# Attention probabilities as two fp16 parts: half of the key tiles by another route to V's product

## The chip, the cores and the metric

The kernel runs on one core of one Trainium2 chip. The metric is the time of one execution on the device, in microseconds (us); lower is better. The engines are PE (TensorE: the matrix products, with PEld its weight loads), DVE (VectorE), ACT (ScalarE), POOL (GpSimd) and SP (SyncE, which here only issues DMAs).

## The reference

One layer over 2048 tokens of width 128: attention, then a mixture of eight experts. All is fp32. The part that matters here:

```python
h = layernorm(x)                                  # (1, 2048, 128)
Q, K, V = h @ Wq.T + bq, h @ Wk.T + bk, h @ Wv.T + bv   # 16 heads of 8
scores = einsum('bhqd,bhkd->bhqk', Q, K) / sqrt(8)
scores = conv1d(scores over keys, conv_w (16, 16, 3), padding 1) + conv_b   # mixes the heads
weights = softmax(scores, axis=-1)
x = x + layernorm(einsum('bhqk,bhkd->bqhd', weights, V).reshape(...) @ Wo.T + bo)
x = x + layernorm(mixture_of_experts(layernorm(x)))   # Sinkhorn gates, top 2 of 8
```

## The kernel before, in words

There are three blocks with a barrier between them: `prologue` (layer norm, Q, K, V), `attention` and `experts`. The change touches the first two.

**Keys.** The convolution over keys is moved into the keys: for head g, POOL multiplies K, shifted by 0, 1 and 2 tokens, by a column of taps and adds the three (lines 428 to 433, on `acc` and `tap`, 128 x 2048 fp32). So each head has keys that span all 128 channels. They are kept as two fp16 parts, `kc_hi` (L445) and `kc_lo` = keys - `kc_hi` (L446), and the queries as `q_hi` and `q_lo`; a score is three fp16 products (L499 to L501).

**Maxima.** The shift of the softmax is found one head ahead, from the high parts alone. The keys of the first and second half of the tokens are added (`pair_sum`, L436) and subtracted (`pair_dif`, L437). For 128 queries, PE multiplies with both (L457, two matmuls each), ACT writes the absolute value of the difference (L564, 128 x 1024) and DVE adds the two and takes the row's maximum (L623): |a - b| + (a + b) is twice the larger one. Sixteen such steps, G, make a head. `MAX_AT` says at which score tile of the head before each is issued: the difference at tile s, the sum at s + 2, DVE's maximum at s + 3. Head h issues the last fourteen steps of head h + 1, then the first two of head h + 2 (at s = 56 and 60). Head 0 must make 18 of them and does so by three extra steps, at s = 22, 38 and 54. Every fourth maximum ACT writes four columns of `negmax` (L582), and SP sends them through DRAM into a row that is spread over all partitions (`shift`, L377 and L381).

**A head.** Each head is 64 score tiles s = 4 x (key tile) + (query chunk), 16 key tiles of 128 keys by 4 chunks of 512 queries. PE writes the tile into one of three PSUM banks; DVE adds the shift row and writes `probs` (L636), a ring of four key tiles; ACT takes the exponential of two tiles at once, in place (L598). At s = 11, 19, ..., 59, and at s = 3 of the next head, PE multiplies two whole key tiles with V (L513): the weight is V's 8 columns with a column of ones for the softmax's sum, padded to 32 (`vpad`), and the four query chunks use the four 32-column tiles of the array. This product is fp32. At s = 5 of the next head DVE transposes the result and copies it into `U` (L642, L644).

**Orders.** Every engine runs an order written out by hand, and waits on semaphores that count steps. PE's order within a score tile is: score, then a maximum product if one is due, then V's product if one is due. POOL's order is one head's keys after another, each step waiting for the one before; it makes the keys of head g while head g - 1 runs, and waits for a head's end before it writes the high and low parts.

Of the kernel before, what the change touches and what calls it, by code (L numbers as in the profile page):

```python
# [24 lines left out]
ACT = mybir.ActivationFunctionType  # L25
ALU = mybir.AluOpType
# [37 lines left out]
PV_STEP = 2  # L64
PVS = NT // PV_STEP
# [3 lines left out]
MAX_CATCH_UP = (5, 9, 13)  # L69
MAX_AT = {(h, kt * NC): (h + 1) * NT + kt + MAX_LEAD for h in range(1, H - 1) for kt in range(NT) if h < H - 2 or kt < NT - MAX_LEAD}  # L70
MAX_AT |= {(0, s): NT + i for i, s in enumerate(sorted([kt * NC for kt in range(1, NT)] + [kt * NC + 2 for kt in MAX_CATCH_UP]))}
# [10 lines left out]
POOL_STEPS = ["taps", "tap0", "tap1", "sum1", "tap2", "sum2", "pair_sum", "pair_dif", "bias", "khi", "klo", "values"]  # L82


def pool_count(head, step):

    return (head - 1) * len(POOL_STEPS) + POOL_STEPS.index(step) + 1

# [14 lines left out]
def build(nc, query, Wq, bq, Wk, bk, Wv, bv, Wo, bo, conv_w, conv_b, gate_W, W_gate, W_up, W_down, out):  # L103
# [13 lines left out]
    with top:  # L117
# [3 lines left out]
            ident=sb("ident", [P, P]), identb=sb("identb", [P, P], BF16),  # L121
# [8 lines left out]
        with ExitStack() as mid:  # L130
# [7 lines left out]
                kc_hi=sb("kc_hi", [P, 2, S], F16), kc_lo=sb("kc_lo", [P, 2, S], F16),  # L138
                vpad=sb("vpad", [P, 2, NT, VW]), cb=sb("cb", [P, 2, 2]),

                kc_scratch=sb("kc_scratch", [P, 2 * S]),
                pair_sum=sb("pair_sum", [P, 2, S // 2], F16), pair_dif=sb("pair_dif", [P, 2, S // 2], F16),
# [4 lines left out]
            with ExitStack() as ctx:  # L147
                shift_rows = nc.dram_tensor("shift_rows", (H, S), BF16, kind="Internal").ap()
                attention(nc, *alloc(ctx), keep, attn, W_gate, W_up, W_down, shift_rows)
# [4 lines left out]
def prologue(nc, sb, ps, sem, keep, attn, query, Wq, bq, Wk, bk, Wv, bv, Wo, bo, conv_w, conv_b,  # L154
             gate_W):

    ident, identb, onesf, x = (keep[n] for n in ("ident", "identb", "onesf", "x"))
    q_hi, q_lo, kT, V = (attn[n] for n in ("q_hi", "q_lo", "kT", "V"))
    taps_all, cb_all, vpad, cb = (attn[n] for n in ("taps_all", "cb_all", "vpad", "cb"))
    kc_hi, kc_lo, pair_sum, pair_dif = (attn[n] for n in ("kc_hi", "kc_lo", "pair_sum", "pair_dif"))  # L160
# [19 lines left out]
    q_done, q_ready, q_lo_ready = sem("q_done"), sem("q_ready"), sem("q_lo_ready")  # L180
# [4 lines left out]
    with nc.Block() as block:  # L185
        @block.sync
        def _(sp):
# [13 lines left out]
            sp.dma_start(cb[:, 0, 0:1], conv_b[0:1].partition_broadcast(P)).then_inc(taps_in, 16)  # L201
# [5 lines left out]
        def _(pool):  # L207
            nc.gpsimd.memset(ident[:, :], 0.0).then_inc(const_step, 1)
            nc.gpsimd.memset(vpad[:, :, :, :], 0.0).then_inc(const_step, 1)
            pool.wait_ge(const_step, 2)  # L210
# [4 lines left out]
            nc.gpsimd.memset(vpad[:, :, :, DH:DH + 1], 1.0).then_inc(consts_ready, 1)  # L215
# [4 lines left out]
            for c in range(NC):  # L220
                cols = slice(c * BANK, (c + 1) * BANK)
                pool.wait_ge(q_ready, 2 * (c + 1))
                nc.gpsimd.tensor_tensor(q_lo[:, cols], q32[:, cols], q_hi[:, cols], ALU.subtract).then_inc(q_lo_ready, 1)

        @block.scalar
        def _(act):
# [25 lines left out]
            for c in range(NC):  # L252
                act.wait_ge(v_done, c + 1)
                nc.scalar.activation(V[:, c * TPC:(c + 1) * TPC, :], v_bank[c][:, :].rearrange("p (t c) -> p t c", t=TPC),
                                     ACT.Copy).then_inc(v_ready, 1)

        @block.vector
        def _(dve):
# [8 lines left out]
            dve.wait_ge(consts_ready, 1)  # L267
            nc.vector.tensor_copy(identb[:, :], ident[:, :])
# [14 lines left out]
            dve.wait_ge(taps_in, 16 * (DH + 2))  # L283

            nc.vector.tensor_scalar(cb_all[:, 1, :], cb_all[:, 0, :], -SQD, None, ALU.mult)
            nc.vector.tensor_scalar(cb[:, 0, 1:2], cb[:, 0, 0:1], -SQD, None, ALU.mult)
# [7 lines left out]
            nc.vector.tensor_tensor(pair_sum[:, 0, :], acc[:, 0:S // 2], acc[:, S // 2:S], ALU.add)  # L294
            nc.vector.tensor_tensor(pair_dif[:, 0, :], acc[:, 0:S // 2], acc[:, S // 2:S], ALU.subtract)
# [28 lines left out]
def attention(nc, sb, ps, sem, keep, attn, W_gate, W_up, W_down, shift_rows):  # L324


    ident, identb, U = (keep[n] for n in ("ident", "identb", "U"))
    q_hi, q_lo, kT, V = (attn[n] for n in ("q_hi", "q_lo", "kT", "V"))
    taps_all, cb_all, vpad, cb = (attn[n] for n in ("taps_all", "cb_all", "vpad", "cb"))
    kc_hi, kc_lo, pair_sum, pair_dif = (attn[n] for n in ("kc_hi", "kc_lo", "pair_sum", "pair_dif"))  # L330
# [5 lines left out]
    taps = sb("taps", [P, KS])  # L336
    mx, negmax = sb("mx", [P, 2, NT]), sb("negmax", [P, NT], BF16)
    shift = sb("shift", [P, 2, NC, BANK], BF16)
# [4 lines left out]

    first_ready, first_values_ready, pool_step = sem("first_ready"), sem("first_values_ready"), sem("pool_step")
# [3 lines left out]
    pv_done, pv_copied, oT_step = sem("pv_done"), sem("pv_copied"), sem("oT_step")  # L348
    negmax_out, shift_in = sem("negmax_out"), [[sem(f"shift_in{par}{c}") for c in range(NC)] for par in range(2)]
    raw_in = [sem("raw_even_in"), sem("raw_odd_in")]  # L350
# [15 lines left out]
    def prep_bank(n):  # L366

        return max_ps[:, n % NC, :].rearrange("p (j c) -> p j c", j=FT)

    with nc.Block() as block:  # L370
# [35 lines left out]
        def _(pool):  # L406

            nc.gpsimd.tensor_scalar(kc_hi[:, 0, :], acc, 1.0, 0.0, ALU.mult, ALU.add).then_inc(first_ready, 1)
            pool.wait_ge(first_ready, 1)
            nc.gpsimd.tensor_tensor(kc_lo[:, 0, :], acc, kc_hi[:, 0, :], ALU.subtract).then_inc(first_ready, 1)  # L410
            pool.wait_ge(first_ready, 2)

            def first_values():
# [4 lines left out]
                nc.gpsimd.tensor_copy(vpad[:, 0, :, 0:DH], V[:, :, 0:DH]).then_inc(first_values_ready, 1)  # L418
                pool.wait_ge(first_values_ready, 2)

            for g in range(1, H):
                def step(ins, name):
                    ins.then_inc(pool_step, 1)
# [753 lines left out]
```

## Time and profile before

| | us |
|---|---|
| median of 3 runs (1542.67 to 1543.81) | 1543.65 |
| the profiled execution | 1542.89 |
| its span, first to last instruction | 1541.0 |
| PE busy | 1460.8 (95%) |
| DVE busy | 1205.0 (78%) |
| ACT busy | 1048.9 (68%) |
| POOL busy | 568.3 (37%) |
| mean granted clock of PE | 0.983 |

The busy shares are means over stages with different limits: the prologue ends at 33 us, attention at about 1217, the experts take the rest. PE's busy time counts pipelined matmuls whose ends are modelled, so two neighbours overlap: what one costs is read from start to start. "Idle before" is the time in which the engine stood still just ahead of an instruction, with the instruction that ended it.

### The profile page before, as it was taken

To read this page: it belongs to the slowest core of one execution; us is meant where nothing else is said; L and a number is where in the kernel's file an instruction comes from. 1 tells how busy PE (TensorE), PEld (TensorE's weight loads), DVE (VectorE), ACT (ScalarE), POOL (GpSimd) and SP (SyncE) were. 2 spreads that over 40 slices of the span, in tenths; PEclk is the share of its full clock that TensorE was granted. 3 is DMA by queue.
4 is the path that set the end of the run, shared out by engine and by line. 5 is a ranking of instruction groups with operands and counts; after the bars stand their busy time and mean duration, and the time that the engine had idled before them with its cause. 6 is when DMAs were issued, how large, how long until landed. Compare 5 with 4: busy or idle time off the path is not lost. (4 is left out here: it accounts for less than half of the span.)

```text
span 1541.0 us, 23953 instructions
## 1 busy us (share of the span) xinstructions
PE 1460.8 (95%) x8765; PEld 656.0 (43%) x8765; DVE 1205.0 (78%) x2209; ACT 1048.9 (68%) x1202; POOL 568.3 (37%) x338
## 2 busy tenths in 40 slices
PE   5889999999999999999999999999999669899997
PEld 3333334333434333433433333433345346556655
DVE  5777888888888888888888888888888778855464
ACT  4766777777777777777777777777767455465564
POOL 4932433426060606243341606061000015455654
PEclk9999999999999999999999999999999869999999
DMA  1000010000000100001110000010303000000000
GB/s 38 1 8 7 8 8 8 11 8 8 8 8 8 11 8 8 8 8 8 9 10 8 8 8 8 8 11 8 62 10 108 1 1 1 2 8 1 6 7 7
DMA packets 25334, 18.08 MB, mean 12 GB/s; under 512 B 12680, under 2 KB 21136, under 8 KB 25232
## 3 DMA queue, kind: packets, MB, share of 16 engines
q1 hardware_dynamic: 25232, 16.76, 7.9%
q8 instruction: 60, 0.98, 0.3%
q14 instruction: 42, 0.34, 0.1%
HBM read 15.64 MB, written 1.11 MB: 11 GB/s over the span
## 5 line engine op out<-in xcount | busy, mean ns | idle before, releaser
L636 DVE TENSOR_TENSOR probs<-score_pv_ps,shift 128x512 f32<-128x512 f32 x1024 | 666.2, 686 | 199.7 <-PE score_pv_ps L501 196.2
L598 ACT ACTIVATE probs<-probs,cb 128x1024 f32<-128x1024 f32 x512 | 587.5, 1147 | 196.7 <-DVE probs L636 193.4
L499 PE MATMUL score_pv_ps<-q_hi,kc_hi 128*128 128x512 f16 x1024 | 390.6, 381 | 6.6 <-ACT shift L569 4.2
L500 PE MATMUL score_pv_ps<-q_lo,kc_hi 128*128 128x512 f16 x1024 | 389.1, 380 | 0.0
L501 PE MATMUL score_pv_ps<-q_hi,kc_lo 128*128 128x512 f16 x1024 | 389.1, 380 | 0.0
L564 ACT ACTIVATE dif_abs<-max_ps 128x1024 f32<-128x1024 f32 x248 | 251.6, 1014 | 120.9 <-PE max_ps L457 119.3
L623 DVE CUSTOM_DVE_ANT_0 dif_abs<-max_ps,dif_abs 128x1024 f32<-128x1024 f32 x248 | 301.2, 1215 | 0.8 <-ACT dif_abs L564 0.8
L513 PE MATMUL score_pv_ps<-probs,vpad 128*32 128x512 f32 x2048 | 247.9, 602 | 2.0 <-ACT probs L598 2.0
L442 POOL COPY cb<-cb_all 128x2 f32<-128x2 f32 x15 | 2.8, 185 | 626.7 <-ACT probs L598 626.6
L499 PEld LDWEIGHTS score_pv_ps<-q_hi,kc_hi 128*128 128x128 f16 x1024 | 99.8, 97 | 233.5 <-DVE probs L636 140.1
L756 POOL TENSOR_TENSOR a_lo<-a,a_hi 128x512 f16<-128x512 f32 x128 | 147.9, 1161 | 124.7 <-ACT a_hi L819 117.6
L457 PE MATMUL max_ps<-pair_sum,q_hi 128*128 128x512 f16 x496 | 148.8, 382 | 8.2 <-DVE mx L623 7.5
L968 DVE SCALAR_TENSOR_TENSOR a<-sg,ebank 128x512 f32<-128x512 f32 x128 | 86.2, 683 | 87.2 <-ACT sg L812 87.1
L501 PEld LDWEIGHTS score_pv_ps<-q_hi,kc_lo 128*128 128x128 f16 x1024 | 100.4, 98 | 121.5 <-issue 1.1
L457 PE MATMUL max_ps<-pair_dif,q_hi 128*128 128x512 f16 x496 | 148.5, 381 | 0.4
L500 PEld LDWEIGHTS score_pv_ps<-q_lo,kc_hi 128*128 128x128 f16 x1024 | 100.4, 98 | 89.1 <-issue 1.1
L433 POOL TENSOR_TENSOR kc_scratch<-kc_scratch 128x2048 f32<-128x2048 f32 x30 | 136.8, 4561 | 2.5
L812 ACT ACTIVATE sg<-ebank 128x512 f32<-128x512 f32 x128 | 76.0, 595 | 79.3 <-PE ebank L1113 79.0
L513 PEld LDWEIGHTS score_pv_ps<-probs,vpad 128*32 128x32 f32 x2048 | 53.6, 109 | 133.6 <-issue 130.7
L819 ACT ACTIVATE a_hi<-a 128x512 f16<-128x512 f32 x128 | 79.9, 624 | 32.7 <-DVE a L968 32.3
L1130 PE MATMUL ebank<-wdT_hi,a_hi 128*128 128x128 f16 x512 | 87.6, 219 | 0.9 <-POOL a_lo L756 0.9
L1131 PE MATMUL ebank<-wdT_lo,a_hi 128*128 128x128 f16 x512 | 87.6, 219 | 0.0
(194 smaller groups left out, 1435.0 us busy)
## 6 DMA issues: line engine op xcount, KB each, us to landing
shift<-shift_rows SPq DMA_DIRECT2D x60, 128.0 KB, 4.2
kc_scratch<-L_ffn_W_down SPq DMA_DIRECT2D x2, 1024.0 KB, 5.3
x<-L_attn_query SPq DMA_DIRECT2D x4, 256.0 KB, 4.1
out<-x SPq DMA_DIRECT2D x4, 256.0 KB, 2.4
shift_rows<-negmax SPq DMA_DIRECT2D x60, 1.0 KB, 3.0
taps_all<-L_attn_conv_w SPq DMA_DIRECT2D x8, 3.0 KB, 2.2
w_raw<-L_attn_Wq SPq DMA_DIRECT2D x1, 64.0 KB
w_raw<-L_attn_Wk SPq DMA_DIRECT2D x1, 64.0 KB
```

What stands on the lines that cost most here:

```text
L433: step(nc.gpsimd.tensor_tensor(acc, acc, tap, ALU.add), f"sum{t}")
L457: mm = nc.tensor.matmul(banks[:, 2 * which + k, :], q_tiles[:, t // TPC, t % TPC, :], keys[:, g % 2, k * BANK:(k + 1) * BANK], start=True, ...
L499: nc.tensor.matmul(dst, kc_hi[:, par, ks], q_hi[:, qs], start=True, stop=False)
L500: nc.tensor.matmul(dst, kc_hi[:, par, ks], q_lo[:, qs], start=False, stop=False)
L501: nc.tensor.matmul(dst, kc_lo[:, par, ks], q_hi[:, qs], start=False, stop=True).then_inc(score_done, 1)
L513: mm = nc.tensor.matmul(pv_ps[c * VW:(c + 1) * VW, :], vpad[:, par, kt, :], probs[:, (h * NT + kt) % PRING, c, :], start=(kt == 0), stop=( ...
L564: nc.scalar.activation(dif_abs[:, G % 2, :].rearrange("p (b k) -> p b k", b=2), max_banks(G)[:, 2:4, :], ACT.Abs).then_inc(dif_ready, 1)
L598: nc.scalar.activation(two, two, ACT.Exp, bias=cb[:, par, 0:1], scale=1.0 / SQD).then_inc(exp_done, 1)
L623: nc.vector.tensor_tensor_reduce(two, max_banks(G)[:, 0:2, :], two, 1.0, LOWEST, ALU.add, ALU.max, mx[:, g % 2, t:t + 1]).then_inc(max_rea ...
L636: nc.vector.tensor_tensor(probs[:, (h * NT + kt) % PRING, c, :], score_bank(h, s), shift[:, par, c, :], ALU.add).then_inc(sub_done, 1)
L756: nc.gpsimd.tensor_tensor(a_lo[:, e % 2, j, :], a32[:, n % ARING, :], a_hi[:, e % 2, j, :], ALU.subtract).then_inc(a_lo_ready, 1)
L1130: nc.tensor.matmul(dst, a_hi[:, e % 2, j, xs], keep["wdT_hi"][:, n, :], start=(j == 0), stop=False)
```

## The change

Of the sixteen key tiles of heads 1 to 14, the eight even ones (three of head 0, none of head 15) go to V's product as two fp16 parts. Once the exponential is there, the high part is written as fp16, for tiles 0, 2, 6 and 10 by ACT and for 4, 8, 12 and 14 by POOL; POOL then subtracts it from the fp32 probabilities and writes the low part as fp16. Both parts are multiplied with one weight that holds V's high part in columns 0 to 8 and V's low part from column 16 on; POOL adds the two halves of the result into `U`. Exponentials are scaled by 2^7 and V by 2^5, which cancel. The parts lie in a ring of four, in space that the experts' weights use later.

A slot of `probs` whose tile is split is free once the low part is written, not once PE has used it. `v_products` lists the key tiles of each block of V's product: a block of an inner head holds an odd tile and the even tile three before it, so [1], [3, 0], [5, 2], ..., [13, 10], [15, 14, 12].

The maximum of a and b is now a + relu(b - a): ReLU stands where the absolute value stood, the first half of `kc_hi` stands where `pair_sum` stood, and `kc_hi` has three buffers. POOL makes the taps, high part and difference of head h + 2 during head h, between the splits, and the low part of head h + 1 at the start of head h. The `taps` and `cb` copies are gone. The shift row is fp32 instead of bf16. In the prologue the low part of the queries moves behind the barrier, and DVE writes the first head's `kc_hi`. Head 0's 18 maximum steps stand every 3.1 tiles.

```diff
+SPLIT, SPLIT_FIRST, HI_BY_ACT = (0, 2, 4, 6, 8, 10, 12, 14), (6, 8, 12), (0, 2, 6, 10)
+SPLIT_RING = 4
-MAX_AT |= {(0, s): NT + i for i, s in enumerate(sorted([kt * NC for kt in range(1, NT)] + [kt * NC + 2 for kt in MAX_CATCH_UP]))}
+MAX_AT |= {(0, NC + i * 31 // 10): NT + i for i in range(NT + MAX_LEAD)}
-POOL_STEPS = ["taps", "tap0", "tap1", "sum1", "tap2", "sum2", "pair_sum", "pair_dif", "bias", "khi", "klo", "values"]
+POOL_STEPS = ["tap0", "tap1", "sum1", "tap2", "sum2", "khi", "dif", "klo", "values", "values_hi", "values_lo"]
+def v_products(h):
+    lag = {kt: min((kt + 5) // 2, PVS) if kt in splits(h) else (kt + 2) // 2 for kt in range(NT)}
+    return [sorted((kt for kt in range(NT) if lag[kt] == n), reverse=True) for n in range(1, PVS + 1)]
...
 # prologue
-            for c in range(NC):
-                cols = slice(c * BANK, (c + 1) * BANK)
-                pool.wait_ge(q_ready, 2 * (c + 1))
-                nc.gpsimd.tensor_tensor(q_lo[:, cols], q32[:, cols], q_hi[:, cols], ALU.subtract).then_inc(q_lo_ready, 1)
-            nc.vector.tensor_tensor(pair_sum[:, 0, :], acc[:, 0:S // 2], acc[:, S // 2:S], ALU.add)
-            nc.vector.tensor_tensor(pair_dif[:, 0, :], acc[:, 0:S // 2], acc[:, S // 2:S], ALU.subtract)
+            nc.vector.tensor_copy(kc_hi[:, 0, :], acc[:, :])
+            nc.vector.tensor_tensor(pair_dif[:, 0, :], acc[:, S // 2:S], acc[:, 0:S // 2], ALU.subtract)
...
 # attention, POOL
+            nc.gpsimd.tensor_tensor(q_lo[:, :], tap, q_hi[:, :], ALU.subtract).then_inc(first_ready, 1)
+            def split(h, kt):
+                if kt not in splits(h):
+                    return
+                n = splits_through(h, kt) - 1
+                src = probs[:, (h * NT + kt) % PRING, :, :].rearrange("p c q -> p (c q)")
+                if kt in HI_BY_ACT:
+                    pool.wait_ge(act_hi_ready, hi_by_act_through(h, kt))
+                else:
+                    pool.wait_ge(exp_done, h * EXPS + (kt + 1) * NC // 2)
+                    reuse_of_split(pool, h, kt)
+                    nc.gpsimd.tensor_scalar(probs_hi[n % SPLIT_RING], src, 1.0, 0.0, ALU.mult, ALU.add).then_inc(pool_hi_ready, 1)
+                    pool.wait_ge(pool_hi_ready, n + 1 - hi_by_act_through(h, kt))
+                nc.gpsimd.tensor_tensor(probs_lo[n % SPLIT_RING], src, probs_hi[n % SPLIT_RING], ALU.subtract).then_inc(split_ready, 1)
+            for h in range(H):
+                low, new = h + 1 < H, h + 2 < H
+                if low:
+                    low_keys(h + 1)
+                    next_values(h + 1)
+                split(h, 0)
+                if new:
+                    tap_product(h + 2, 0)
+                split(h, 2)
+                if h:
+                    result(h - 1)
+                if new:
+                    tap_product(h + 2, 1)
+                split(h, 4)
+                if new:
+                    tap_sum(h + 2, 1)
+                split(h, 6)
+                if new:
+                    tap_product(h + 2, 2)
+                split(h, 8)
+                if new:
+                    tap_sum(h + 2, 2)
+                split(h, 10)
+                if new:
+                    high_keys(h + 2)
+                    pair_keys(h + 2)
+                split(h, 12)
+                split(h, 14)
+            result(H - 1)
...
 # attention, PE
-                        pe.wait_ge(pool_step, pool_count(G // NT, "pair_dif"))
+                        pe.wait_ge(pool_step, pool_count(G // NT, "dif"))
+                    if kt in splits(h):
+                        n = splits_through(h, kt) - 1
+                        pe.wait_ge(split_ready, n + 1)
+                        for part, is_lo in ((probs_hi[n % SPLIT_RING], False), (probs_lo[n % SPLIT_RING], True)):
+                            for c in range(NC):
+                                mm = nc.tensor.matmul(pv_ps[c * VW:(c + 1) * VW, :], vsplit[:, par, kt // 2, :], part[:, c * BANK:(c + 1) * BANK],
+                                                      start=first and not is_lo, stop=last and is_lo, tile_position=(0, c * VW))
...
 # attention, ACT
-                                     ACT.Abs).then_inc(dif_ready, 1)
+                                     ACT.Relu).then_inc(dif_ready, 1)
+                nc.scalar.activation(probs_hi[n % SPLIT_RING].rearrange("p (c q) -> p c q", c=NC), probs[:, (h * NT + kt) % PRING, :, :],
+                                     ACT.Copy).then_inc(act_hi_ready, 1)
+                    before = s // NC - 1
+                    if s % NC == 1 and before in splits(h) and before in HI_BY_ACT:
+                        high_probs(h, before)
...
 # attention, DVE
-                if h or kt >= PRING:
-                    dve.wait_ge(pv_done, (h * NT + kt - PRING) // PV_STEP + 1)
+                if c == 0 and (h or kt >= PRING):
+                    g, k = divmod(h * NT + kt - PRING, NT)
+                    if k in splits(g):
+                        dve.wait_ge(split_ready, splits_through(g, k))
+                    else:
+                        dve.wait_ge(pv_done, v_products_with(g, k))
-                nc.vector.tensor_copy(U[:, :, h, :], oT[:, :].rearrange("p (t r) -> p t r", r=VW)[:, :, 0:VR]).then_inc(oT_step, 1)
```

## Rows read from the trace of the kernel before

**Rows 1.** Windows: length, busy us (instructions) by engine, granted clock, DMA; one head

```profile
646.10:717.40 71.30, 71.25 (x386) 28.20 (x385) 59.93 (x99) 52.54 (x53) 26.41 (x12) 1.00 0.10 8
```

**Rows 2.** Order of time, start us, duration us; one pair of key tiles

```profile
700.98 1.92 PE L513 MATMUL score_pv_ps<-probs,vpad 128*32 128x512 f32 x16
...
706.08 0.38 PE L501 MATMUL score_pv_ps<-q_hi,kc_lo 128*128 128x512 f16 x1
...
706.57 0.69 DVE L636 TENSOR_TENSOR probs<-score_pv_ps,shift 128x512 f32<-128x512 f32 x1 [0.39 <-PE score_pv_ps L501]
...
707.30 1.15 ACT L598 ACTIVATE probs<-probs,cb 128x1024 f32<-128x1024 f32 x1 [0.58 <-DVE probs L636]
...
709.85 1.92 PE L513 MATMUL score_pv_ps<-probs,vpad 128*32 128x512 f32 x16
```

**Rows 3.** Costs by line: count | busy us, mean ns | idle before; ACT

```profile
L598 ACT ACTIVATE probs<-probs,cb 128x1024 f32<-128x1024 f32 x512 | 587.5, 1147 | 196.7 <-DVE probs L636 193.4
L564 ACT ACTIVATE dif_abs<-max_ps 128x1024 f32<-128x1024 f32 x248 | 251.6, 1014 | 120.9 <-PE max_ps L457 119.3 <-DVE mx L623 1.6
L819 ACT ACTIVATE a_hi<-a 128x512 f16<-128x512 f32 x128 | 79.9, 624 | 32.7 <-DVE a L968 32.3
```

**Rows 4.** Costs by line: POOL

```profile
L433 POOL TENSOR_TENSOR kc_scratch<-kc_scratch 128x2048 f32<-128x2048 f32 x30 | 136.8, 4561 | 2.5
L446 POOL TENSOR_TENSOR kc_lo<-kc_scratch,kc_hi 128x2048 f16<-128x2048 f32 x15 | 61.4, 4090 | 1.3
L432 POOL TENSOR_SCALAR kc_scratch<-kT,taps 128x2048 f32<-128x2048 f32 x30 | 59.2, 1973 | 2.9
L437 POOL TENSOR_TENSOR pair_dif<-kc_scratch 128x1024 f16<-128x1024 f32 x15 | 35.6, 2371 | 1.2
L445 POOL TENSOR_SCALAR kc_hi<-kc_scratch 128x2048 f16<-128x2048 f32 x15 | 28.5, 1898 | 1.4
L449 POOL COPY vpad<-V 128x128 f32<-128x128 f32 x15 | 4.3, 290 | 1.0
L756 POOL TENSOR_TENSOR a_lo<-a,a_hi 128x512 f16<-128x512 f32 x128 | 147.9, 1161 | 124.7 <-ACT a_hi L819 117.6
```

**Rows 5.** Waits: who waited for whom, us in total, times, longest

```profile
POOL cb L442 <- ACT probs L598: 626.6, 14, 52.5
...
DVE probs L636 <- DMA shift<-shift_rows: 3.1, 2, 2.5
```

**Rows 6.** Order of time: PE in head 0, a pair with a catch-up step

```profile
81.93 1.92 PE L513 MATMUL score_pv_ps<-probs,vpad 128*32 128x512 f32 x16
...
93.12 0.62 PE L457 MATMUL max_ps<-pair_sum,q_hi 128*128 128x512 f16 x2 [1.35 <-DVE mx L623]
...
94.32 1.92 PE L513 MATMUL score_pv_ps<-probs,vpad 128*32 128x512 f32 x16
```

**Rows 7.** Order of time: the start, from the prologue's end to the first score

```profile
22.04 10.56 POOL L223 TENSOR_TENSOR q_lo<-kc_scratch,q_hi 128x512 f16<-128x512 f32 x4 [19.15 <-ACT kc_scratch L249]
...
29.43 2.17 DVE L295 TENSOR_TENSOR pair_dif<-kc_scratch 128x1024 f16<-128x1024 f32 x1
...
32.96 1.01 PE L457 MATMUL score_pv_ps<-pair_dif,q_hi 128*128 128x512 f16 x2 [6.23 <-PEq L185]
...
56.19 4.74 ACT L569 ACTIVATE shift<-score_pv_ps 128x512 bf16<-128x512 f32 x4
...
60.98 0.61 PE L499 MATMUL score_pv_ps<-q_hi,kc_hi 128*128 128x512 f16 x1 [4.25 <-ACT shift L569]
```

**Rows 8.** Windows: three stretches with a pause of PE in or ahead of them

```profile
61.00:66.00 5.00, 5.00 (x12) 1.77 (x13) 2.08 (x3) 1.15 (x1) 4.78 (x4) 0.50 0.00 0
81.90:94.30 12.40, 10.33 (x53) 3.73 (x52) 8.95 (x15) 8.56 (x9) 9.84 (x4) 1.00 0.06 2
1212.80:1216.60 3.80, 3.62 (x16) 0.61 (x16) 0.10 (x1) 0.00 (x0) 0.00 (x0) 0.55 0.00 0
```

**Rows 9.** Order of time: attention's last product with V

```profile
1212.84 3.62 PE L513 MATMUL score_pv_ps<-probs,vpad 128*32 128x512 f32 x16 [2.03 <-ACT probs L598]
```

More of the change, by code:

```diff
@@ L77, with splits, splits_through, hi_by_act_through @@
 PREP_LOADS = 6
-POOL_STEPS = ["taps", "tap0", "tap1", "sum1", "tap2", "sum2", "pair_sum", "pair_dif", "bias", "khi", "klo", "values"]
+POOL_STEPS = ["tap0", "tap1", "sum1", "tap2", "sum2", "khi", "dif", "klo", "values", "values_hi", "values_lo"]
 def pool_count(head, step):
     return (head - 1) * len(POOL_STEPS) + POOL_STEPS.index(step) + 1
+def splits(h):
+    return SPLIT_FIRST if h == 0 else SPLIT if h < H - 1 else ()
+def splits_through(h, kt):
+    return sum(len(splits(g)) for g in range(h)) + sum(k <= kt for k in splits(h))
+def hi_by_act_through(h, kt):
+    return sum(k in HI_BY_ACT for g in range(h) for k in splits(g)) + sum(k <= kt and k in HI_BY_ACT for k in splits(h))
+def v_products(h):
+    lag = {kt: min((kt + 5) // 2, PVS) if kt in splits(h) else (kt + 2) // 2 for kt in range(NT)}
+    return [sorted((kt for kt in range(NT) if lag[kt] == n), reverse=True) for n in range(1, PVS + 1)]
+def v_products_with(h, kt):
+    return h * PVS + next(n for n, kts in enumerate(v_products(h)) if kt in kts) + 1
 def mean_and_variance(nc, link, st, mean, var, scratch):
@@ L342, in attention @@
     pv_ps = score_pv_ps[:, SRING, :]
+    probs_hi, probs_lo = ([keep[w + part][:, :, :].rearrange("p (i a) b -> p i (a b)", i=2)[:, i, :] for w in ("wdT_", "wuT_") for i in range(2)]
+                          for part in ("hi", "lo"))
     first_ready, first_values_ready, pool_step = sem("first_ready"), sem("first_values_ready"), sem("pool_step")
@@ L368, in prep_bank, with reuse_of_split @@
         return max_ps[:, n % NC, :].rearrange("p (j c) -> p j c", j=FT)
+    def reuse_of_split(engine, h, kt):
+        n = splits_through(h, kt) - 1 - SPLIT_RING
+        before = [(g, k) for g in range(h + 1) for k in splits(g)]
+        if n >= 0:
+            engine.wait_ge(pv_done, v_products_with(*before[n]))
     with nc.Block() as block:
@@ new lines, in tap_product, with tap_sum, high_keys @@
+            def tap_product(g, t):
+                dst = tap if t else acc
+                step(nc.gpsimd.tensor_scalar(dst, kT[:, t:t + S], taps_all[:, g, t:t + 1], 0.0, ALU.mult, ALU.add), g, f"tap{t}")
+            def tap_sum(g, t):
+                step(nc.gpsimd.tensor_tensor(acc, acc, tap, ALU.add), g, f"sum{t}")
+            def high_keys(g):
+                if g >= 3:
+                    pool.wait_ge(score_done, (g - 2) * TILES)
+                step(nc.gpsimd.tensor_scalar(kc_hi[:, g % 3, :], acc, 1.0, 0.0, ALU.mult, ALU.add), g, "khi")
@@ L457, in max_products @@
                     mm = nc.tensor.matmul(banks[:, 2 * which + k, :], q_tiles[:, t // TPC, t % TPC, :],
[L458 removed]
+                                          keys[:, k * BANK:(k + 1) * BANK], start=True, stop=True)
                 mm.then_inc(max_done, 1)
@@ new lines, in times_v @@
+                for kt in kts:
+                    first, last = m == 0 and kt == kts[0], m == PVS - 1 and kt == kts[-1]
+                    if kt in splits(h):
[6 more added lines that the diff above has]
+                    else:
+                        pe.wait_ge(exp_done, h * EXPS + (kt + 1) * NC // 2)
+                        for c in range(NC):
+                            mm = nc.tensor.matmul(pv_ps[c * VW:(c + 1) * VW, :], vpad[:, par, kt, :], probs[:, (h * NT + kt) % PRING, c, :],
+                                                  start=first, stop=last, tile_position=(0, c * VW))
```

178 lines of the change are left out of this document (90 added, 88 removed).

## The prediction

> **What bounds the kernel now.** I read the windows by engine first, then the order of time of one pair of key tiles, then the costs by line, then the waits. In one steady head of 71.3 us [rows 1] PE is busy 71.25 us, DVE 59.9, ACT 52.5 and POOL 26.4, at full granted clock: PE sets the pace. One pair of key tiles (8 score tiles) repeats every 709.85 - 700.98 = 8.87 us [rows 2]. In it V's fp32 product of two key tiles takes 1.92 us. The other 32 matmuls (24 scores, 8 for the maxima) share the remaining 6.95, 0.217 each. POOL does nothing for most of a head: fourteen waits of about 45 us each for the end of a head's exponentials [rows 5]. The change takes work from the full engine and fills the empty one; the question is whether POOL's long instructions come in time.
>
> **V's product.** A record row of 16 in 1.92 us [rows 2] is 8 fp32 matmuls of two passes, four 32-column tiles side by side, so one key tile costs four passes of 0.217 = 0.87 plus a share of about 0.1 us at each change of shape. A split tile sends two fp16 parts through the same four column tiles. If these also run side by side it costs 2 x 0.217 = 0.43 and saves 0.43. Nothing in the trace shows fp16 in this shape. The bounds are 0.53 saved (0.96 against 0.43) and 0.78 lost (eight matmuls one after another, 1.74); I take 0.43, since the fp32 records of the same tiles do run side by side. 3 + 14 x 8 = 115 split tiles give 49.5 us of PE time; a head falls from 71.3 to 67.9 us of PE work.
>
> **POOL's new load.** With the 0.08 us that follows a step which waits for itself (idle over count in [rows 4]): a low part has the form of the low keys, 4.09; a high part that of the high keys, 1.98; tap product 2.06, sum 4.64, high keys 1.98, difference 2.45, low keys 4.17; the three small value steps about 1.0 (the one of today is 0.29) and the result's addition about 0.5 (under the 1.16 of a 512-column one). Per head: 8 x 4.09 + 4 x 1.98 + 3 x 2.06 + 2 x 4.64 + 1.98 + 2.45 + 4.17 + 1.5 = 66.2 us. That fits into 67.9, but only if POOL hardly ever waits.
>
> **ACT's new load.** The high part 128x2048 by ACT is in no row. From 0.62 us at 512 columns and 1.15 at 1024 [rows 3], a straight line gives 2.2; with the 1.01 of the other 1024-column row, which like a copy takes no bias column, 1.8. I take 1.93 and keep both ends. Four make 7.7: ACT goes to 60 of 67.9 us. ReLU for Abs moves nothing: same shape, same engine.
>
> **The wait that comes.** POOL's order in head h is written out. High keys and difference of head h+2 stand behind the split of key tile 10. But PE issues the first maximum product of head h+2 at score tile s = 56 of head h, and waits there for this difference; scores 57 and later stand behind it. Today those keys are ready tens of us ahead. The loop from one such point to the next:
> PE from the tile s = 56 to s = 13 of the next head: 7.8 + 8.9 + 6.3 = 22.9 us (scores 0.65, maxima 0.43, V's blocks at their new cost). Then subtract and exponential, from the last score matmul's start at 706.08 to the end of ACT's exponential at 708.45 [rows 2], 2.37, less the 0.22 already counted; ACT's high part 1.93; hand-off 0.13. Together 27.1.
> From there POOL has no pause: low part of tile 2 4.09, result 0.5, tap 2.06, tile 4 6.07, sum 4.64, tile 6 4.09, tap 2.06, tile 8 6.07, sum 4.64, tile 10 4.09, high keys 1.98, difference 2.45: 42.7.
> The head therefore takes 69.8 to 69.9 us, not 67.9: PE stands still about 2 us at s = 56. The shorter loop from ACT's high part of tile 10 alone gives 1.8, so the wait doesn't hang on one term. Until then PE has 2 us to spare, so small delays of ACT's crowded pairs cost nothing there; once POOL were faster they would. The probability ring holds four key tiles, 17 us of PE's pace; by the same times the splits end 0.5 us (tile 12) to 2.7 us (tile 2) before their slot is wanted, so DVE isn't held first.
> Heads 1 to 13 carry new keys and gain 71.3 - 69.9 = 1.4 each, 18.2. Head 14 carries none: 3.4. Head 0 splits three tiles: 1.3.
>
> **Other edits.** Start: the 10.56 us of low query parts leave POOL's chain ahead of the barrier, after which PE starts at 32.96; DVE's last step ended 31.60, stretched by POOL beside it [rows 7]. I take 3.0 (1 to 3.5); the part moved behind the barrier is hidden by the 22 us of head 0's maxima. The shift copies (4.74 us, with a stride [rows 7]) become plain, the matmuls ahead of them fp32 with a strided output that no row prices: 1.0 gained, between 4 lost and 3 gained. Head 0: three pairs with a catch-up take 94.32 - 81.93 = 12.39 [rows 6] against 8.87. Of the 3.5 more, 0.87 is work and stays, 2.65 is waiting for the maximum (1.35 in one wait). Steps every 3.1 tiles make many small such waits, about 4 us: 4 gained (0 to 8). The shift rows double to fp32; DVE has waited for them 3.1 us in all [rows 5], and the wait at s = 56 covers as much again; without it, up to 0.5 per head. U's copy leaves DVE, where there is slack.
> Sum: 18.2 + 3.4 + 1.3 + 3.0 + 1.0 + 4.0 = 30.9 us. The profiled execution took 1542.89 us (span 1541.0), the median of the runs 1543.65: 0.8 apart. 1543.65 - 30.9 is about 1512.
>
> **Rivals.**
> 1. No wait at s = 56: PE's work bounds. 13 x 2.0 less: 1486. For it: 2 of 70 us is the difference of two large sums, and each term has an error. Against: two loops give it.
> 2. The wait lowers PE's clock. After 2.03 us of idle [rows 9] V's block took 3.62 instead of 1.92 us, granted 0.55 [rows 8], about the 1.2 GHz level; after 1.35 us [rows 6] it stayed at 1.00 [rows 8]. My wait lies between. From 61.0 on, after 4.25 us of idle, five us went by at 0.50 [rows 7, 8]: 2.5 us lost per fall. In all 13 heads that is 32 us: 1544; in half of them 1528. The Trainium skill (TensorE: Matmul & The Clock Gate, "HAM oscillation") says that pauses in a stream of matmuls drop the array to its lower clock and that the work behind them starts cold; by that rule the later time is the one to expect, and the row at 0.55 agrees, the one at 1.00 does not.
> 3. Slower: POOL's instructions stretch beside DVE. The 512-column subtractions of q_lo took 10.56 / 4 = 2.64 each beside DVE's steps from SBUF to SBUF [rows 7], against 1.16 for the same shape later [rows 4]. Place: the 42.7 us of POOL's loop; 1% of it costs 5.6 us over 13 heads, so it decides from 5.6% on; at 10% the time is 1512 + 56 = 1568. Against: low keys took 4.09 in heads where DVE is 84% busy, and DVE's instructions there read one operand from PSUM. The Trainium skill (SBUF — State Buffer, "Who interferes with whom") says that DVE shares a read port with GpSimd only where it takes two SBUF inputs or runs in a two-port mode; by that rule there is no stretch, and the row of 4.09 agrees.
> 4. The fp16 column tiles run one after another: 115 x 0.78 = 90 us more where 49.5 less was meant, beside 8 gained elsewhere: 1626. Against: the fp32 record rows.
>
> **How the numbers follow.** Forecast 0.44, rival 1 0.22, rival 2 0.20 (spread from 1515 to 1545), rival 3 0.10, rival 4 0.04. About 0.2%, 3 us, can be told from no change. Faster: the first two, and 0.15 of rival 2: 0.81. Same: 0.06, from rival 2's end and small stretches. Slower: 0.13. The range reaches to rival 1 with all its gains at the start (1480) and to rival 2 in every head (1546).
>
> **What would show it.** A wait of PE for POOL's difference at s = 56, near 2 us, in 13 heads; heads near 69.9 us; POOL over 90% busy in them with its one pause ahead of tile 2; V's block near 1.5 us; low parts at 4.1; granted clock at 1.00 behind the wait. Heads at 68 us without that wait make rival 1 right; 0.5 behind it, rival 2; low parts over 4.3, rival 3. Wrong altogether: PE waiting elsewhere for more than a us per head, on ACT or on the ring.

## The result and the profile after

Four runs of the changed kernel took 1516.19 us in the median (1514.67 to 1520.88), four of the kernel before 1543.22 (1542.67 to 1543.81). The ratio is 0.983, with a 95% interval from 0.9807 to 0.9853: 27 us faster. The profiled execution of after took 1515.19 us (span 1513.4), that of before 1542.89 (1541.0); the ledger below is made of these two, 27.6 us apart.

The first view is that of the windows by engine, which answers [rows 1]: length, then busy us (instructions) of PE, PEld, DVE, ACT and POOL, granted clock, DMA share and GB/s. Each window is one head of the kernel after, from one transposition of DVE to the next.

```profile
631.43:701.11 69.68, 67.68 (x385) 28.35 (x384) 59.78 (x98) 58.61 (x56) 63.91 (x22) 1.00 0.07 16
701.11:772.47 71.36, 69.37 (x386) 28.79 (x384) 59.84 (x98) 58.63 (x56) 65.72 (x28) 0.98 0.06 16
```

POOL's 26 us have become 64 to 66, and PE, which was idle for 0.05 us in the head of [rows 1], is idle for 2.0 us in both. Yet the heads differ by 1.7 us: in the second one PE is also busy for longer with as many matmuls, and its granted clock is below 1.00. Heads 1 to 13 are of these two kinds: five take 69.64 to 69.69, eight 71.33 to 71.41; in before they take 71.3, and the first of them 72.34.

The waits of after (who waited for whom, us in total, times, longest) hold the predicted line: thirteen waits of 1.95 to 2.04 us, and one of 0.59 in head 0.

```profile
PE max_ps L569 <- POOL pair_dif L468: 26.4, 14, 2.0
```

Order of time of PE behind two of these waits (start us, duration us, in brackets the idle time ahead and who ended it):

```profile
685.36 0.59 PE L569 MATMUL max_ps<-pair_dif,q_hi 128*128 128x512 f16 x2 [2.00 <-POOL pair_dif L468]
685.79 0.38 PE L611 MATMUL score_pv_ps<-q_hi,kc_hi 128*128 128x512 f16 x1
686.01 0.38 PE L612 MATMUL score_pv_ps<-q_lo,kc_hi 128*128 128x512 f16 x1
...
688.26 1.06 PE L635 MATMUL score_pv_ps<-probs,vpad 128*32 128x512 f32 x8
689.14 0.40 PE L630 MATMUL score_pv_ps<-wdT_hi,vsplit 128*32 128x512 f16 x4
689.36 0.40 PE L630 MATMUL score_pv_ps<-wdT_lo,vsplit 128*32 128x512 f16 x4
689.69 0.39 PE L611 MATMUL score_pv_ps<-q_hi,kc_hi 128*128 128x512 f16 x1
...
755.04 0.86 PE L569 MATMUL max_ps<-pair_dif,q_hi 128*128 128x512 f16 x2 [1.99 <-POOL pair_dif L468]
755.69 0.63 PE L611 MATMUL score_pv_ps<-q_hi,kc_hi 128*128 128x512 f16 x1
756.12 0.63 PE L612 MATMUL score_pv_ps<-q_lo,kc_hi 128*128 128x512 f16 x1
...
758.88 0.38 PE L611 MATMUL score_pv_ps<-q_hi,kc_hi 128*128 128x512 f16 x1
```

Read the starts. Behind the first pause a score begins every 0.22 us, behind the second, as long as the first, every 0.43, until 758.88; the window from 755.0 to 760.0 has a granted clock of 0.66, a mix of the 1.2 and the 2.4 GHz level. That is the 1.7 us. The middle of the fence prices the split against [rows 2]: a high and a low part, four column tiles each, start 0.22 us apart, and V's block with one fp32 and one split tile ends 1.43 us after its start (688.26 to 689.69) instead of 1.86 (700.98 to 702.84 in before): 0.43 saved, the number taken.

POOL's loop, in its order of time, with its two pauses, and then its and ACT's new operations among the costs by line (count | busy us, mean ns | idle before them), beside [rows 3, 4]:

```profile
704.32 4.11 POOL L506 TENSOR_TENSOR wuT_lo<-probs,wuT_hi 128x2048 f16<-128x2048 f32 x1 [1.92 <-ACT wuT_hi L696]
708.41 1.98 POOL L452 TENSOR_SCALAR kc_scratch<-kT,taps_all 128x2048 f32<-128x2048 f32 x1
712.34 4.11 POOL L506 TENSOR_TENSOR wdT_lo<-probs,wdT_hi 128x2048 f16<-128x2048 f32 x1 [1.95 <-ACT wdT_hi L696]
...
752.53 2.36 POOL L468 TENSOR_TENSOR pair_dif<-kc_scratch 128x1024 f16<-128x1024 f32 x1
```

```profile
L506 POOL TENSOR_TENSOR wdT_lo<-probs,wdT_hi 128x2048 f16<-128x2048 f32 x58 | 237.9, 4102 | 56.2 <-ACT wdT_hi L696 52.7
L504 POOL TENSOR_SCALAR wdT_hi<-probs 128x2048 f16<-128x2048 f32 x29 | 55.0, 1898 | 2.4
L512 POOL TENSOR_TENSOR U<-oT 128x144 f32<-128x144 f32 x16 | 8.1, 509 | 69.3 <-DVE oT L774 69.3
L696 ACT ACTIVATE wdT_hi<-probs 128x2048 f16<-128x2048 f32 x29 | 55.0, 1896 | 0.0
```

From 712.34, the low part of tile 2, to the end of the difference at 754.89 POOL runs 42.55 us without a pause.

Last, the start, which answers [rows 7], and attention's last product with V, which answers [rows 9]:

```profile
27.56 1.22 DVE L318 TENSOR_TENSOR pair_dif<-kc_scratch 128x1024 f16<-128x1024 f32 x1
29.07 4.10 POOL L441 TENSOR_TENSOR q_lo<-kc_scratch,q_hi 128x2048 f16<-128x2048 f32 x1 [12.89 <-POOLq L212]
29.08 0.59 PE L569 MATMUL score_pv_ps<-pair_dif,q_hi 128*128 128x512 f16 x2 [2.59 <-PEq L212]
50.40 1.06 ACT L689 ACTIVATE shift<-score_pv_ps 128x512 f32<-128x512 f32 x2
53.28 0.39 PE L611 MATMUL score_pv_ps<-q_hi,kc_hi 128*128 128x512 f16 x1 [0.69 <-ACT shift L689]
1186.14 1.92 PE L635 MATMUL score_pv_ps<-probs,vpad 128*32 128x512 f32 x16 [1.97 <-ACT probs L721]
```

PE starts its maxima 3.9 us earlier and its scores 7.7 us earlier; the pauses ahead of both are short now, and neither is followed by slow matmuls. The ledger, in us of the two profiled executions (DVE's transposition closes each head):

| stretch | before | after | difference | forecast |
|---|---|---|---|---|
| start to the first score | 60.98 | 53.28 | -7.7 | -4.0 (barrier 3.0, shift copies 1.0) |
| first score to first transposition | 90.50 | 83.73 | -6.8 | -5.3 (steps 4.0, splits 1.3) |
| heads 1 to 13 | 928.36 | 919.19 | -9.2 | -18.2 |
| head 14 | 69.58 | 66.52 | -3.1 | -3.4 |
| head 15 | 67.09 | 65.41 | -1.7 | 0 |
| rest | 324.49 | 325.27 | +0.8 | 0 |

Two things are to be explained: half of the gain of heads 1 to 13 is missing, and the start gave 14.5 instead of 9.3.

### The profile page after: what moved, and what is told of

The parts are those of the page before. It is cut to its first block and busy times, and to the rows that moved or that the text cites. A ratio compares the mean times of both kernels' runs of the same rounds, so it can differ in the third digit from the quotient of the medians.

```text
span 1513.4 us, 23639 instructions
## 1 busy us (share of the span) xinstructions
PE 1419.7 (94%) x8781; PEld 662.3 (44%) x8781; DVE 1197.6 (79%) x2192; ACT 1131.8 (75%) x1259; POOL 1114.2 (74%) x513
## 5 line engine op out<-in xcount | busy, mean ns | idle before, releaser
L721 ACT ACTIVATE probs<-probs,cb_all 128x1024 f32<-128x1024 f32 x512 | 581.6, 1144 | 140.0 <-DVE probs L766 138.6
L506 POOL TENSOR_TENSOR wdT_lo<-probs,wdT_hi 128x2048 f16<-128x2048 f32 x58 | 237.9, 4102 | 56.2 <-ACT wdT_hi L696 52.7
L506 POOL TENSOR_TENSOR wuT_lo<-probs,wuT_hi 128x2048 f16<-128x2048 f32 x57 | 234.0, 4105 | 47.5 <-ACT wuT_hi L696 44.1
L569 PE MATMUL max_ps<-kc_hi,q_hi 128*128 128x512 f16 x496 | 151.5, 388 | 3.5 <-DVE mx L749 2.9
L635 PE MATMUL score_pv_ps<-probs,vpad 128*32 128x512 f32 x1128 | 147.6, 604 | 2.1 <-ACT probs L721 2.1
L569 PEld LDWEIGHTS max_ps<-pair_dif,q_hi 128*128 128x128 f16 x496 | 55.0, 113 | 84.5 <-issue 32.9
L452 POOL TENSOR_SCALAR kc_scratch<-kT,taps_all 128x2048 f32<-128x2048 f32 x45 | 88.9, 1976 | 0.5
```

The costliest lines, as they stand in the source:

```text
L506: nc.gpsimd.tensor_tensor(probs_lo[n % SPLIT_RING], src, probs_hi[n % SPLIT_RING], ALU.subtract).then_inc(split_ready, 1)
L569: mm = nc.tensor.matmul(banks[:, 2 * which + k, :], q_tiles[:, t // TPC, t % TPC, :], keys[:, k * BANK:(k + 1) * BANK], start=True, stop=True)
L635: mm = nc.tensor.matmul(pv_ps[c * VW:(c + 1) * VW, :], vpad[:, par, kt, :], probs[:, (h * NT + kt) % PRING, c, :], start=first, stop=last, ...
L721: nc.scalar.activation(two, two, ACT.Exp, bias=cb_all[:, 0, h:h + 1], scale=1.0 / SQD).then_inc(exp_done, 1)
```

## The experiments

The theory: PE's pause for POOL's difference costs its 2.0 us, and in eight of thirteen heads 1.7 more, because PE's clock falls behind it. The rivals: other work of the heads got longer, or POOL's amount of work and not its order is the bound.

**Matmuls in the pause.** Eight matmuls are issued ahead of PE's wait in heads 1 to 13. They write a PSUM bank that the product behind the wait overwrites, so nothing uses their results:

```diff
+                        for _ in range(8 if G // NT >= 3 else 0):
+                            nc.tensor.matmul(max_ps[:, 2, :], q_tiles[:, 0, 0, :], kc_hi[:, (G // NT - 2) % 3, 0:BANK], start=True, stop=True)
```

> Eight matmuls whose result is overwritten (1.7 us) are put on PE ahead of its wait at s = 56 in heads 1 to 13; the wait's end stays where it is, and PE's pause shrinks from 2.0 to about 0.3 us. Theory: the 1.7 us by which eight of these heads are longer than the others (71.4 against 69.7) is the clock that falls in the pause; then all are 69.7 us long, at 1.00, and the time is 1516 - 8 x 1.7 = about 1502. Rival: those heads are long for another reason (a late DMA, ACT); then the time stays at 1516 and some heads at 71.4.

Measured 1502.23 us (1500.99 to 1503.86), ratio 0.9736 (0.972 to 0.9753). All thirteen heads take 69.61 to 69.67, and the pause that is left is 0.20 us. Nothing was made earlier; PE is only kept at work while it waits, so the 1.7 us are the clock's alone and the head of 69.66 is POOL's loop.

**GpSimd's steps moved, first way.** In the first kernel both tap products stand one split earlier and the result's addition ahead of the split of tile 2:

```diff
-                split(h, 0)
                 if new:
                     tap_product(h + 2, 0)
-                split(h, 2)
+                split(h, 0)
                 if h:
                     result(h - 1)
                 if new:
                     tap_product(h + 2, 1)
+                split(h, 2)
                 split(h, 4)
```

In the second only that addition is moved:

```diff
                 if new:
                     tap_product(h + 2, 0)
-                split(h, 2)
                 if h:
                     result(h - 1)
+                split(h, 2)
                 if new:
                     tap_product(h + 2, 1)
```

> POOL's order alone is changed: tap products 0 and 1 of head h + 2 and the result's addition stand ahead of the splits of tiles 0 and 2, in the 2 to 3 us in which POOL waits there for ACT's high parts (two pauses in each head of the changed kernel, 2.9 and 1.95 us in one of them). Theory: PE's 2.0 us wait at s = 56 is the end of POOL's loop, which gets 0.5 + 2.06 us shorter; the wait goes, the granted clock stays at 1.00, and heads 1 to 13 fall from 69.7 or 71.4 us to 67.9, some 38 us less than 1516: about 1479. Rival: something else (the ring of probabilities, ACT's crowded pairs) is nearly as late; then the wait moves to another place and the time stays above 1495.

> Only the result's addition (0.5 us) is moved ahead of the split of tile 2. Theory: the pause at s = 56 falls from 2.0 to 1.5 us, all heads get 0.5 us shorter, and fewer of them see the clock fall: 69.2 us without a fall, 1516 - 6.5 = 1509 if eight still fall, 1496 if none does. Rival: POOL's loop isn't what PE waits for: no change, 1516.

Measured 1498.58 us (1496.93 to 1498.77), ratio 0.9712 (0.9696 to 0.9728), and 1498.15 (1497.33 to 1498.65), ratio 0.9711 (0.9695 to 0.9727). The first missed its 1479 by far. The two are the same kernel in effect: heads 1 to 13 take 69.30 to 69.33, with a wait of 1.61 to 1.64 in each and no fall behind any. What the first expectation overlooked stands in the prediction itself: the shorter loop, from ACT's high part of tile 10, gives 1.8. In after POOL starts the low part of tile 10 0.54 us behind the end of ACT's copy; in both kernels here 0.14 to 0.15 behind it, a hand-off, and then runs without a pause to the difference. What stands ahead of tile 10 no longer counts. In the first kernel the time won is a wait of 2.20 us for ACT's copy of tile 6. Its waits, and its order of time at tile 10:

```profile
PE max_ps L569 <- POOL pair_dif L468: 21.0, 13, 1.6
```

```profile
666.67 1.89 ACT L696 ACTIVATE wdT_hi<-probs 128x2048 f16<-128x2048 f32 x1
...
668.71 4.11 POOL L506 TENSOR_TENSOR wdT_lo<-probs,wdT_hi 128x2048 f16<-128x2048 f32 x1
```

So pauses of 1.6 us left the clock alone in 26 heads out of 26, and pauses of 2.0 us in 5 out of 13 of after.

**GpSimd's steps moved, second way.** Now the difference stands ahead of the low part of tile 10 and no longer hangs on that copy:

```diff
+                if new:
+                    tap_product(h + 2, 0)
                 split(h, 0)
-                if new:
-                    tap_product(h + 2, 0)
-                split(h, 2)
                 if h:
                     result(h - 1)
                 if new:
                     tap_product(h + 2, 1)
+                split(h, 2)
                 split(h, 4)
                 if new:
                     tap_sum(h + 2, 1)
-                split(h, 6)
-                if new:
                     tap_product(h + 2, 2)
+                split(h, 6)
                 split(h, 8)
                 if new:
                     tap_sum(h + 2, 2)
-                split(h, 10)
-                if new:
                     high_keys(h + 2)
                     pair_keys(h + 2)
+                split(h, 10)
                 split(h, 12)
                 split(h, 14)
```

> The changed kernel with only the order of GpSimd's steps of a head changed: each tap's product stands one or two split parts earlier, and the high keys and the pair differences of head h+2 stand ahead of the low part of tile 10, not behind it, so that they hang on no copy of ScalarE after tile 6's. Theory (PE's wait at step 56 is for the pair differences and nothing else is late behind it): no wait there, no fall of the clock, heads 1 to 13 at PE's own 67.9 us, 1498 - 13 x 1.4 = about 1480. Rival (GpSimd's 66 us of work with its waits for ScalarE is by then as long as PE's, so that the wait moves to the V products of tiles 10 to 14 or to the low keys of the next head): heads at 69 to 70, 1495 to 1505.

Measured 1474.87 us (1473.71 to 1476.39), ratio 0.9563 (0.9547 to 0.958): the fastest kernel of this study, 41 us below the changed one, with the same work in another order. One of its heads in the windows by engine, and POOL's order of time there:

```profile
677.40:744.92 67.52, 67.52 (x386) 28.45 (x384) 59.55 (x98) 58.40 (x56) 64.87 (x25) 1.00 0.07 17
```

```profile
621.10 4.11 POOL L506 TENSOR_TENSOR wdT_lo<-probs,wdT_hi 128x2048 f16<-128x2048 f32 x1 [1.46 <-ACT wdT_hi L694]
...
654.75 2.40 POOL L468 TENSOR_TENSOR pair_dif<-kc_scratch 128x1024 f16<-128x1024 f32 x1
657.23 4.09 POOL L506 TENSOR_TENSOR wdT_lo<-probs,wdT_hi 128x2048 f16<-128x2048 f32 x1
```

PE is busy for the whole of the head, at full clock, and in heads 1 to 13 it never waits for POOL's difference. POOL has about the 65 us of work that it has in the changed kernel: its order was the bound, not its amount.

**GpSimd's amount.** The changed kernel, with all high parts made by POOL:

```diff
-SPLIT, SPLIT_FIRST, HI_BY_ACT = (0, 2, 4, 6, 8, 10, 12, 14), (6, 8, 12), (0, 2, 6, 10)
+SPLIT, SPLIT_FIRST, HI_BY_ACT = (0, 2, 4, 6, 8, 10, 12, 14), (6, 8, 12), ()
```

> The changed kernel with one part undone: all eight high parts of a head are made by GpSimd, none by ScalarE. GpSimd then has four more operations of 1.90 us per head, 66 + 8 = 74 us of work, ScalarE 8 us less. Theory (GpSimd's loop is what PE waits for at step 56 of a head): GpSimd bounds the heads at 74 to 75 us, 1 to 13 then cost 13 x 4 = 50 us more than in the changed kernel, 1555 to 1575. Rival (PE waits for ScalarE's part of the loop, not for GpSimd's): the wait at step 56 gets shorter, 1500 to 1516.

Measured 1572.89 us (1569.88 to 1573.83), ratio 1.0198 (1.018 to 1.0215). A head takes 75.1 us of which POOL is busy 72.4, and PE waits up to 5.2 for the difference. ACT's share of the high parts is what makes the split pay at all in this order.

```profile
637.00:712.08 75.08, 69.89 (x384) 28.83 (x384) 59.83 (x98) 52.81 (x53) 72.42 (x29) 0.95 0.07 15
```

**No splits.** The changed kernel with every product of V in fp32:

```diff
-SPLIT, SPLIT_FIRST, HI_BY_ACT = (0, 2, 4, 6, 8, 10, 12, 14), (6, 8, 12), (0, 2, 6, 10)
+SPLIT, SPLIT_FIRST, HI_BY_ACT = (), (), ()
```

> No key tile is split: all sixteen go to V's product in fp32, all else is as changed. Theory: what the other edits give by themselves, 14.5 us up to the first transpose less 1.3 for head 0's three splits, and nothing in heads 1 to 13, whose new keys are ready long before s = 56: 71.3 us per head, 1543 - 13 = about 1530. Rival: the shorter result on DVE and the new buffers are worth something in each head: under 1524. The other way round, if the splits alone give the gain, about 1540.

Measured 1522.68 us (1521.39 to 1522.9), ratio 0.9869 (0.9853 to 0.9886). The rival holds: 20 us of the 27 come from the edits beside the split, and the split, for all its work, gives 6.5 in the changed kernel. With the better order it gives 1522.7 - 1474.9 = 48. Heads 1 to 13 take 70.93 here, eight pairs of 8.87 [rows 2], not the 71.33 of before; 70.93 - 67.52 = 3.41, or 0.43 for each split tile.

**Whose 0.4 us per head that is.** In before one distance between V's blocks per head is 9.27, not 8.87. DVE's order of time there:

```profile
651.85 0.71 DVE L642 STREAM_TRANSPOSE oT<-score_pv_ps 128x512 f32<-128x512 f32 x1
652.60 0.30 DVE L644 COPY U<-oT 128x144 f32<-128x144 f32 x1
```

The next maximum starts 1.4 us behind the copy's start, and PE loses 0.4 at that place. In the run the addition into U goes back to DVE, in the kernel with the better order:

```diff
-                if h:
-                    result(h - 1)
...
                 nc.vector.transpose(oT[:, :], pv_ps).then_inc(pv_copied, 1)
+                dve.wait_ge(pv_copied, h + 1)
+                oT_tiles = oT[:, :].rearrange("p (t r) -> p t r", r=VW)
+                nc.vector.tensor_tensor(U[:, :, h, :], oT_tiles[:, :, 0:VR], oT_tiles[:, :, VW // 2:VW // 2 + VR], ALU.add).then_inc(U_ready, 1)
```

> The last kernel (differences earlier, 1474.9 us) with one part of the change undone: the addition that takes a head's result into U is made by DVE behind its transposition, as the copy was in the kernel before. Theory (in the kernel before, DVE's copy of 0.30 us held up its next maximum, and PE with it: the distance between V's blocks there is 9.27 instead of 8.87 us once per head): heads 1 to 14 at 67.9 instead of 67.5, 15 x 0.4 = 6 us more, 1481. Rival (DVE has slack, as the prediction had it, and the 0.4 us comes from another edit, such as the plain ReLU instead of the absolute value): heads at 67.5, 1475.

Measured 1481.5 us (1480.63 to 1482.05), ratio 0.96 (0.9584 to 0.9616): heads of 67.95, 6.6 us more in all. DVE is 88% busy in a head, and 0.4 us on it at that place is 0.4 us of the head.

**The start.** q's low part goes back ahead of the barrier, first in the changed kernel, then in the one with the better order, whose heads don't vary:

```diff
+            for c in range(NC):
+                cols = slice(c * BANK, (c + 1) * BANK)
+                pool.wait_ge(q_ready, 2 * (c + 1))
+                nc.gpsimd.tensor_tensor(q_lo[:, cols], q32[:, cols], q_hi[:, cols], ALU.subtract)
...
-            nc.gpsimd.tensor_tensor(q_lo[:, :], tap, q_hi[:, :], ALU.subtract).then_inc(first_ready, 1)
```

> The changed kernel with one part undone: q's low part is again made by GpSimd in four pieces ahead of the barrier between prologue and attention. Theory (the barrier waits for GpSimd's q_lo, and PE's longer pause there lowers its clock as well): PE's first max product 3.5 to 3.9 us later, a stretch at the lower clock of about 2 us behind it, 1516 + 4 to 6 = 1520 to 1522. Rival (what starts later is made up by GpSimd's earlier low keys, on which the first score waits): first score at 53.3 as before, 1516.

> The kernel with differences earlier (1474.9 us) with one part of the change undone: q's low part ahead of the barrier, as in the run on the changed kernel. Its heads don't fall in clock, so that the whole time shows the start alone. Theory (barrier 3.9 later, a lower clock behind it, the low keys behind both): 6 us more, 1481. Rival (the 6.2 us of the first transpose are in part made up later): 1475 to 1478.

Measured 1523.14 us (1515.35 to 1523.82), ratio 0.9857 (0.9826 to 0.9888), and 1479.14 (1477.43 to 1479.46), ratio 0.9583 (0.9567 to 0.9599). In the traces the first transposition is 6.2 and 6.1 us later, and the second kernel keeps all of it: its last transposition is 6.1 later too. Yet the medians of the runs are only 4.3 apart, the two profiled executions 5.8 (1479.46 and 1473.71). For 1.6 us of the 6.2 come from ahead of the edit. PE's first eight matmuls of the projections, in order of time, in after and then in the first of the two runs:

```profile
15.81 3.67 PE L336 MATMUL bank<-hT,wT 128*128 128x512 f32 x8 [1.21 <-ACT hT L264]
```

```profile
16.00 5.25 PE L340 MATMUL bank<-hT,wT 128*128 128x512 f32 x8 [1.21 <-ACT hT L268]
```

The second run has 5.32 there. Three runs without this edit have 5.07 to 5.57 too (taps earlier, result by DVE, matmuls in the pause), so it differs from one execution to another, and what sets it is not shown. Counted from the first matmul of V's projection behind it, the first transposition comes after 114.26 us in after and in the kernel with the better order, and after 118.64 and 118.68 in the two: 4.4 us for the edit, as the medians have it. PE's first maximum in the first of the two, and the window that follows:

```profile
34.46 1.01 PE L572 MATMUL score_pv_ps<-pair_dif,q_hi 128*128 128x512 f16 x2 [6.20 <-PEq L212]
```

```profile
34.00:38.00 4.00, 3.54 (x9) 1.32 (x10) 1.23 (x2) 1.81 (x2) 3.68 (x2) 0.50 0.00 0
```

With the pause of 6.20 the clock of 0.50 is back, as in before. With the pause of 2.59 in after it isn't there.

**Head 0's steps.** The catch-up maxima go back to their old places, again in both kernels:

```diff
-MAX_AT |= {(0, NC + i * 31 // 10): NT + i for i in range(NT + MAX_LEAD)}
+MAX_AT |= {(0, s): NT + i for i, s in enumerate(sorted([kt * NC for kt in range(1, NT)] + [kt * NC + 2 for kt in (5, 9, 13)]))}
```

> The changed kernel with one part undone: head 0's catch-up max products stand at the steps of the kernel before again (one at each fourth step, three of them two steps further on). Theory (the steps' spread took pauses of PE out of head 0, the 4.0 us of the prediction): first score to first transpose is longer by 4, heads 1 to 14 as in the changed kernel, 1516 + 4 = about 1520. Rival (in the changed kernel the first part of head 0 got shorter only by the clock that no longer fell, and by the splits): no change there, 1516. Since heads 1 to 13 fall or don't fall by chance (1.7 us each), the stretch from the first score to the first transpose in the trace decides, 83.7 in the changed kernel.

> The kernel with differences earlier (1474.9 us) with one part of the change undone: head 0's catch-up maxima at the steps of the kernel before. Theory (as the trace on the changed kernel has it, 2.4 us in head 0 and nothing later): 1477. Rival (the prediction's 4.0): 1479.

Measured 1521.96 us (1517.84 to 1524.17), ratio 0.9863 (0.9838 to 0.9887), and 1478.9 (1477.59 to 1481.35), ratio 0.9591 (0.9575 to 0.9607). From the first score to the first transposition the first takes 86.09 (139.46 - 53.37), 2.4 more than after; the second takes 86.1, against 83.7 in the kernel with the better order and in the four other traces with after's steps and splits there. In the totals that is mixed with the clock: nine heads fell in the first, not eight, and in the second attention's last product took 3.13 us behind a pause of 1.97. The 2.4 is read from the traces, not from the totals; 1479 for the second agrees with the rival's number by that accident.

## Why the prediction was right, and where its steps were not

The forecast was 1512, the measured median is 1516.2, on the forecast's side and inside its range. But the sum of 30.9 us came near 27 by errors of both signs: heads 1 to 13 gave 9.0 less than forecast, the start 5.2 and head 15 1.7 more. That they cancel is luck.

**V's product: as forecast.** 0.43 per split tile, by the block's length and by the run without splits; the fp16 column tiles do run side by side, so rival 4 falls.

**POOL's loads: as forecast.** Low part 4.10 against 4.09, high part 1.98 with its pause, result 0.51, ACT's copy 1.90 against 1.93; POOL's loop 42.55 against 42.7. There was no stretch beside DVE in the heads, so rival 3 falls there.

**The wait: as forecast, in place and length.** 1.95 to 2.04 us in each of heads 1 to 13; where the clock held, a head took 69.66, against 69.9. POOL has a second pause, ahead of tile 0, that the prediction's signs lack; the loop starts behind it.

**Heads 1 to 13: the step that failed.** "A wait of 2 us costs 2 us" was the forecast; that PE's clock falls behind it was rival 2, at 0.20. It fell in eight heads: by the prediction's own sign, 0.5 behind the wait, those eight show rival 2, and five show the forecast. 8 x 1.7 = 13.6 us is more than the 9.0 that are missing from this term (a first head of 72.34 and heads 0.2 shorter than forecast gave the rest back). The size of a fall was off too: I took 2.5 us from the start, where five us went by at 0.50; the slow stretch behind this wait is over after 3.8 (755.04 to 758.88). With 1.7 my own "half of the heads" would have come to 1512 + 11 = 1523 for the rival. The Trainium skill (TensorE: Matmul & The Clock Gate, "HAM oscillation") says that a wait between two groups of matmuls sends the array to its lower clock, so that the next group starts cold. Its example has longer waits, for DMA transfers, and the prediction took it for this shorter one; this trace agrees in eight heads and not in five, at pauses that differ by less than 0.1 us. Which head falls is not told by the pause's length here: 2.00 held and 1.99 fell. The falls come in rows: in after one, three and then four heads, in the two runs on it with the start or head 0's steps undone five and then four. What sets that stays open. It may be why the changed kernel's runs spread over 6 us and those of the kernel without the pause over 2.7; one execution of each was traced, so that is not shown.

**Start: right in sign, too small.** The barrier was priced at 3.0 from the instructions ahead of it; the traces show 4.4: 3.6 at the barrier and 1.5 more because the shorter pause also took the stretch at 0.50 behind it away, less 0.7 for a wait for POOL that head 0 now has. The shift copies were priced at 1.0. In the run with q's low part back, the first score stands 25.7 us behind the first maximum (60.19 - 34.46) against 28.0 in before [rows 7], 2.3 for them; but the pause ahead of the first score fell from 4.25 to 0.69 us, and the 2.5 us at 0.50 behind it [rows 7, 8], which the prediction had in its hands as the price of a fall, were gone as well. Head 0's steps gave 2.4, not 4.0, and its three splits 1.0, not 1.3: without splits the first score and the first transposition are 84.75 apart, in after 83.73. That makes 4.4 + 2.3 + 2.5 + 2.4 + 1.0 = 12.6 of the 14.5; the other 1.9 stay open.

**U's copy: priced at nothing, worth 0.4 per head.** "DVE, where there is slack" was wrong: 60 busy us of 71 are no slack where the next maximum is due. In the changed kernel that gain lies inside the heads that wait for POOL; without the wait PE's floor is 67.52, not 67.9.

**Head 15: not in the forecast.** Its last product with V took 3.62 us behind a pause of 2.03 [rows 9] and takes 1.92 behind one of 1.97: the clock again, 1.7 us, and luck rather than the change's doing, for in three runs here the product took 2.65 to 3.32 behind pauses of 1.96 and 1.97.

So the path that the forecast named was right: V's product, POOL's loop and PE's wait at s = 56. Its price for that wait held in five heads of thirteen. The clock is most of what it got wrong, in three places: a fall behind a pause costs time in the heads, and at the start and in head 15 the falls that went gave it back. U's copy and head 0's steps are errors of their own. Rival 1's 1486 was too high for a kernel without the wait: such a kernel takes 1474.9, as the start, U's copy and head 15 were all under-priced.

## What to carry over

Where a change gives an idle engine long steps, write down the loop between the point where the critical engine needs its result and the point that releases it, with every step that merely stands ahead; here 41 us lay in nothing but the order of GpSimd's steps. Price a pause of TensorE at its length plus the slow stretch that may follow, and look in the profile for pauses that the change removes: their slow stretches are part of the gain. An engine that is 84% busy, as DVE is in before, can be without slack at the step for which the critical engine waits. And line two executions up behind the last thing that both have in common before their starts are compared: here 1.6 of 6.2 us lay ahead of the edit.

## What was not expected of the hardware

The same pause of TensorE, 1.95 to 2.04 us, was followed by matmuls at 0.43 us each in eight heads and at 0.22 in five of one execution; pauses of 1.6 us were followed by 0.22 in all 26.

Two engines stretch each other at the start, both from SBUF to SBUF. Beside POOL's q_lo, DVE's difference of pairs took 2.17 us [rows 7], and 1.22 alone in after; POOL's subtraction took 2.64 per 512 columns there [rows 7], and 4.10 for 2048, 1.03 per 512, behind the barrier. The Trainium skill (SBUF — State Buffer, "Who interferes with whom") says that DVE with two SBUF inputs shares a port with GpSimd; the start agrees, and the heads, where DVE's addition of the shift row has one operand in PSUM, show POOL at its 4.10.
